# A two-layer graph network: the second projection for 16 of 25 tiles as three float32r products

## The chip, the cores and the metric

The kernel runs on one core of a Trainium2 chip. The metric is the device time of one execution in microseconds (us); lower is better. Engines: PE (TensorE, matmuls; PEld its weight loads), VectorE (DVE), ScalarE (ACT), POOL (GpSimd), SP (SyncE, which here only issues DMAs).

## The reference

Two graph layers over 3125 nodes with 1024 features and 50000 edges (sorted by destination), each followed by a residual sum and a layer norm. Layer 0 is graph attention, layer 1 a weighted graph convolution:

```python
# layer 0 (attention over edges and self loops, 4 heads of 256)
xp = (x @ W).reshape(N, H, C)
e = leaky_relu(a_src[src] + a_dst[dst], 0.2)
alpha = softmax of e over the edges of one dst
out = relu(segment_sum(xp[src] * alpha, dst) + bias)
x = layernorm(x + out)
# layer 1
c = edge_w * rsqrt(w_out[src] * w_in[dst])
xs = x * rsqrt(deg_out)[:, None]
agg = segment_sum(xs[src] * c[:, None], dst) * rsqrt(deg_in)[:, None]
out = relu(agg @ W + b)
x = layernorm(x + out)
```

Everything is float32.

## The kernel before

The nodes are padded to 25 tiles (NT) of 128; a tile is two windows of 64. The kernel projects first and then gathers: layer 1 is computed as y = (x1 scaled) @ W1, stored to DRAM as `y_rows`, and the rows of y are gathered per edge block and summed per window. In order of time: preparation and scores; the first projection (`project`, L582, to about 540 us); softmax values; the edge loop of layer 0 (about 610 to 1230 us: POOL gathers rows by indirect DMA, PE multiplies them by one-hot matrices, VectorE adds PSUM to `sums`); the node stage (about 1236 to 1629 us), which this change touches; the edge loop of layer 1 (about 1638 to 2222 us); the output stage.

The node stage is a software pipeline over tiles j, with each engine's order written out by hand and semaphores between them:

- SP: per step `load_x(j+2)` (L380: two DMAs of projected rows, one of x), `store_y(j-1)` (L396), `store_x1(j+1)` (L392). `store_y(j)` waits for `y_ready`, and from j = 2 for the clearing of tile j-2 (`sums_zero1`).
- ScalarE (loop at L824): `deviate(j+1)` (square root, L790), `take_y(j-1)` (L819, PSUM to `y_stage`, scaled, two halves), `normal0(j+1)` (L797, the normalised tile x1), `take_x1T(j+1)` (L813, transposed x1 from PSUM banks 4 and 5 into `x1T`, which lies in `hots`), `scale_self(j+3)` (L785, waits for the DMA of `load_x`).
- POOL: `add_bias(j+3)` (L489, 128x1024), then `clear_sums(j-2)` (L493), which zeroes the area of `sums` where the y tile lay, once it is stored.
- VectorE (loop at L1255): `spread_of(j+1)` and `normal_of(j+1)` (small steps, L1224 to L1234), then `mix0(j+2)`: four steps at L1243, one at L1250, and `measure` (L1213, L1216), which gives the moments. `mix0` waits for `add_bias`.
- PE: per tile `product(j, 0)`, `turn_x1(j+1)` (8 transposes, L690), `product(j, 1)`, `mix_moments(0, j+2)` (L681). A product is, per half c of 512 output columns, 8 matmuls over k:

```python
for k in range(KT):
    ins = pe.matmul(psum[:, 2 * b + c, :], x1T[b][:, k, :], Wt[:, k, c * 512:(c + 1) * 512],
                    start=(k == 0), stop=(k == KT - 1))
```

`Wt` holds W1 (4 MB) in this stage. `sums` is 2 x 25 cells of 522 columns; tile j's y is written into cells 2j and 2j+1 (`y_stage[j]`), whose sums `mix0(j)` has used up. `vals` holds small operands of the stage and is otherwise free. After the stage VectorE waits for all 25 clears and runs `edge_loop(1)`, whose `take_sums` (L1146) adds each visit's product from PSUM to `sums`; a window has about nine visits, in order of windows. POOL starts `gather_rows(1, ...)` after its last clear.

Of the kernel before, what the change touches and what calls it, by code (L numbers as in the profile page):

```python
# [14 lines left out]
P = 128  # L15
N = 3125
NT = -(-N // P)
NP = NT * P
D = 1024
KT = D // P  # L20
# [19 lines left out]
NV = 10  # L40
CELL = 512 + NV
# [38 lines left out]
def gnn_kernel(nc, xT, x_pairs, src_blocks, dst_blocks, w_blocks, W0, att_src, att_dst, bias0, W1, bias1, out):  # L80
    ctx = ExitStack()
    with ctx:
        def sb(name, shape, dt=F32):
            return ctx.enter_context(nc.sbuf_tensor(name, shape, dt))
# [15 lines left out]

        sums = sb("sums", [P, 2 * NT * CELL])
        Wt_all = sb("Wt", [P, KT * D])
        rows = sb("rows", [P, RING * D])
        vals = sb("vals", [P, SPREAD * NV])
        relT = sb("relT", [P, VPAD])
        wT = sb("wT", [P, SPREAD])
        hots = sb("hots", [P, 2 * BATCH * HOT])
# [37 lines left out]

        mix1 = [cut(rows, b * D, D) for b in range(4)]
# [29 lines left out]
        shifted = [mid(2) for _ in range(2)]  # L176

# [105 lines left out]
        for name in """vector_order consts ends_in W0_in att_in xT_in0 xT_in1 xT_in2 xT_in3 xT_in4 xT_scored  # L283
# [16 lines left out]
            x1_ready x1_turned x1T_ready product_ready y_ready x1_stored0 x1_stored1 y_stored0 y_stored1 sums_zero1  # L300
# [26 lines left out]
        def _(eng):  # L327
# [68 lines left out]
            def store_y(j):  # L396
                eng.wait_ge(s["y_ready"], j + 1)
                if j >= 2:
                    eng.wait_ge(s["sums_zero1"], j - 1)
                eng.dma_start(y_dram[j * P:(j + 1) * P, :], y_stage[j]).then_inc(s[f"y_stored{j % 2}"], 16)  # L400
# [49 lines left out]
        def _(eng):  # L450
# [46 lines left out]
            for j in range(-2, NT):  # L497
                if j + 3 < NT:
                    add_bias(j + 3)
                if j >= 2:  # L500
                    clear_sums(j - 2)
# [8 lines left out]
        def _(eng):  # L510
# [173 lines left out]
            def turn_x1(j):  # L684
                eng.wait_ge(s["x1_ready"], j + 1)
                if j >= 1:
                    eng.wait_ge(s["x1T_ready"], j)
                for w in range(2):
                    for cc in range(4):
                        ins = pe.transpose(bank[4 + w][:, cc * P:(cc + 1) * P], x1_out[j % 2][:, w * 512 + cc * P:w * 512 + (cc + 1) * P],  # L690
                                           ident[:, :])
                ins.then_inc(s["x1_turned"], 1)
# [10 lines left out]

            eng.wait_ge(s["self_ready"], 1)
# [4 lines left out]
            for j in range(NT):  # L709
                product(j, 0)  # L710
                if j + 1 < NT:
                    turn_x1(j + 1)
                product(j, 1)
                if j + 2 < NT:
                    mix_moments(0, j + 2)
# [9 lines left out]
        def _(eng):  # L725
# [81 lines left out]
            def take_x1T(j):  # L807
                eng.wait_ge(s["x1_turned"], j + 1)
                if j >= 2:
                    eng.wait_ge(s["product_ready"], 2 * (j - 1))  # L810
                to = x1T[j % 2].rearrange("p (f cc) (w d) -> p w cc f d", f=2, w=2)
                for w in range(2):
                    ins = a.copy(to[:, w], bank[4 + w].rearrange("p (cc f d) -> p cc f d", cc=4, f=2))  # L813
                ins.then_inc(s["x1T_ready"], 1)
# [9 lines left out]
            for j in range(-2, NT + 1):  # L824
# [7 lines left out]
                if j + 3 < NT:  # L832
                    scale_self(j + 3)

# [7 lines left out]
        def _(eng):  # L842
# [303 lines left out]
            def take_sums(layer, u):  # L1146
                wide = CELL if layer == 0 else 512
                j = eng.value_load(tile_of[0:1, u:u + 1], min_val=0, max_val=NW - 1)
                eng.wait_ge(s[f"rows_used{layer}"], RING + u + 1)
# [104 lines left out]

            for j in range(-2, NT - 1):  # L1255
                if j + 1 >= 0:
                    spread_of(0, j + 1)
                    normal_of(0, j + 1)
                if j + 2 < NT:
                    mix0(j + 2)  # L1260

            eng.wait_ge(s["sums_zero1"], NT)
# [68 lines left out]
```

## Time and profile before

| | |
|---|---|
| Median of 3 runs | 2358.51 us (2358.50 to 2361.65) |
| Profiled execution, its own time | 2357.44 us |
| Its span in the profile | 2355.6 us |
| PE busy | 1819.3 us (77%) |
| VectorE busy | 1443.4 us (61%) |
| POOL busy | 1342.5 us (57%) |
| ScalarE busy | 242.6 us (10%) |
| L700, matmuls of the second projection | 800 records, 355.2 us busy, mean 598 ns |
| Mean granted PE clock | 0.939 |

The span is the time between the first and the last instruction of one profiled execution; what the execution takes beside it is 1.8 us. Busy time of PE is summed from records whose ends are modelled, and consecutive matmuls overlap in them, so the time of a matmul is read from how far starts lie apart, or from a merged piece of n records divided by n. An fp32 matmul leaves two records here: the 400 matmuls of L700 are 800 records. In the lists by line, "idle before" is the time in which the engine did nothing ahead of such an instruction, and the name behind it is what ended the wait.

### The profile page before, as it was taken

The page shows a single profiled execution, that of the slowest core. Times are in us where ns is not written, and L with a number is a line of the kernel's source. Part 1 is how long each engine was busy: PE and PEld are TensorE (multiplying, and loading weights), DVE is VectorE, ACT ScalarE, POOL GpSimd, SP SyncE. Part 2 cuts the span into 40 slices and gives each one's busy share as a digit, 9 for nine tenths or more (in the row PEclk, how much of TensorE's full clock was granted, in tenths as well). Part 3 has the DMA queues.
Part 4 walks back from the last instruction along what each step waited for, and adds up shares of the span by engine and source line. Part 5 has one row for each costly group of instructions (what it writes and reads, how often), then busy time and mean ns, then how long its engine had stood idle before and what let it go on. Part 6 is the DMA issues. An engine that isn't in the chain of part 4 may idle for free.

```text
span 2355.6 us, 33058 instructions
## 1 busy us (share of the span) xinstructions
PE 1819.3 (77%) x9816; PEld 941.6 (40%) x9816; DVE 1443.4 (61%) x3055; ACT 242.6 (10%) x413; POOL 1342.5 (57%) x1244
## 2 busy tenths in 40 slices
PE   1979999993577777777777999998777777777510
PEld 0744554552455655655553444443111112121110
DVE  7265555557877777777775333331666666666697
ACT  0010000002100000000003333331000000000033
POOL 2067777771477777777762222222777777777400
PEclk9979999996799999999997999999999999999855
DMA  4714333423499999999985444443999999999886
GB/s 147 236 30 106 106 97 90 120 57 151 160 336 333 329 333 323 335 325 328 340 306 148 140 141 140 143 136 127 352 359 356 357 356 356 346 356 350 292 225 167
DMA packets 191488, 555.57 MB, mean 236 GB/s; under 512 B 46530, under 2 KB 49730, under 8 KB 191340
## 3 DMA queue, kind: packets, MB, share of 16 engines
q0 software_dynamic: 136576, 413.57, 49.7%
q1 hardware_dynamic: 46508, 121.84, 17.4%
q10 hardware_dynamic: 8256, 18.40, 2.1%
q8 instruction: 66, 1.08, 0.2%
q14 instruction: 82, 0.67, 0.1%
HBM read 550.55 MB, written 52.43 MB: 256 GB/s over the span
## 4 chain that ended last, share of the span: by engine, by line
PE 44%; DMA 25%; DVE 10%; issue 10%; POOL 9%; ACT 1%; POOLq 0%; DVEq 0%; SPq 0%; ACTq 0%
PE psum L700 14%; PE psum L588 14%; DMA rows<-y_rows,row_index 12%; DMA rows<-xp_rows,row_index 12%; POOL rows L472 8%; PE psum L653 5%; PE psum L660 4%; PE psum L548 2%; DVE vals L1213 1%; DVE rows L1278 1%; DVE sums L1069 1%; DVE sums L909 1%; PE psum L690 1%; PE psum L607 1%; PE psum L597 1%
## 5 line engine op out<-in xcount | busy, mean ns | idle before, releaser
L1153 DVE TENSOR_TENSOR sums<-sums,psum 128x522 f32 (+1 forms) x880 | 609.0, 692 | 381.5 <-PE psum L660 210.0
L472 POOL DMA_INDIRECT rows<-xp_rows,row_index x440 | 488.9, 1111 | 213.9 <-issue 99.4
L653 PE MATMUL psum<-rows,hots 128*64 128x256 f32 x3520 | 474.1, 394 | 156.8 <-DMA rows<-xp_rows,row_index 114.4
L660 PE MATMUL psum<-rows,hots 128*64 128x512 f32 x1760 | 459.5, 614 | 133.6 <-DMA rows<-y_rows,row_index 125.5
L472 POOL DMA_INDIRECT rows<-y_rows,row_index x440 | 445.0, 1011 | 136.8 <-issue 94.8
L465 POOL DMA_INDIRECT sums<-source_scores,row_index x296 | 310.7, 1050 | 172.7 <-issue 89.9
L700 PE MATMUL psum<-Wt,hots 128*128 128x512 f32 x800 | 355.2, 598 | 0.0
L588 PE MATMUL psum<-Wt,rows 128*128 128x512 f32 x800 | 352.1, 598 | 0.0
L653 PEld LDWEIGHTS psum<-rows,hots 128*64 128x64 f32 x3520 | 263.1, 138 | 213.1 <-issue 117.5
L660 PEld LDWEIGHTS psum<-rows,hots 128*64 128x64 f32 x1760 | 110.5, 136 | 482.5 <-DVE sums L1153 244.6
L588 PEld LDWEIGHTS psum<-Wt,rows 128*128 128x128 f32 x800 | 151.4, 192 | 181.2 <-issue 181.2
L489 POOL TENSOR_TENSOR rows<-rows,vals 128x1024 f32<-128x1024 f32 x25 | 58.9, 2356 | 279.8 <-ACT rows L785 279.8
L700 PEld LDWEIGHTS psum<-Wt,hots 128*128 128x128 f32 x800 | 149.3, 191 | 170.0 <-issue 170.0
L656 PEld LDWEIGHTS psum<-vals,hots 128*64 128x64 f32 x880 | 122.1, 139 | 59.1 <-issue 2.7
L1138 DVE TENSOR_TENSOR hots<-hots,vals 128x1024 f32<-128x1024 f32 x110 | 134.2, 1220 | 0.0
L1224 DVE TENSOR_TENSOR vals<-vals,psum 128x2 f32<-128x2 f32 x50 | 7.6, 153 | 205.0 <-PE psum L681 205.0
L681 PE MATMUL psum<-vals 128*128 128x4 f32 x100 | 22.3, 293 | 118.9 <-DVE vals L1216 118.9
L1129 DVE TENSOR_TENSOR hots<-iota_f,relT 128x256 f32<-128x256 f32 x220 | 92.3, 420 | 32.1 <-POOL sums L493 32.0
L656 PE MATMUL psum<-vals,hots 128*64 128x10 f32 x880 | 102.9, 190 | 0.0
L790 ACT ACTIVATE vals<-vals 128x2 f32<-128x2 f32 x50 | 10.1, 203 | 732.7 <-DVE vals L1226 732.7
L797 ACT ACTIVATE rows<-rows,vals 128x512 f32<-128x512 f32 x100 | 75.8, 807 | 31.2 <-DVE vals L1234 31.2
L1011 DVE TENSOR_SCALAR sums<-sums 128x128 bf16<-128x128 bf16 x450 | 76.8, 275 | 0.0
(214 smaller groups left out, 1150.4 us busy)
## 6 DMA issues: line engine op xcount, KB each, us to landing
rows<-x_pairs SPq DMA_DIRECT2D x50, 512.0 KB, 5.5
rows<-xT SPq DMA_DIRECT2D x40, 512.0 KB, 4.2
xp_rows<-rows ACTq DMA_DIRECT2D x25, 512.0 KB, 4.9
rows<-xp_rows SPq DMA_DIRECT2D x50, 256.0 KB, 4.8
x_pairs<-rows SPq DMA_DIRECT2D x25, 512.0 KB, 3.0
y_rows<-sums SPq DMA_DIRECT2D x25, 512.0 KB, 2.6
out<-rows SPq DMA_DIRECT2D x48, 256.0 KB, 3.3
Wt<-W SPq DMA_DIRECT2D x2, 4096.0 KB, 15.4
```

Of the source, the lines that this page charges most:

```text
L465: gp.indirect_dma_start(asT3[:, u, :], None, as_dram, bass.IndirectOffsetOnAxis(ap=row_index[:, u:u + 1], axis=0), bounds_check=NP - 1, oo ...
L472: gp.indirect_dma_start(row_ring[u % RING], None, table, bass.IndirectOffsetOnAxis(ap=row_index[:, u:u + 1], axis=0), bounds_check=NP - 1, ...
L588: ins = pe.matmul(bank[XP_BANKS[b % 2][c]][:, :], xT_ring[b][:, k, :], Wt[:, k, c * 512:(c + 1) * 512], start=(k == 0), stop=(k == KT - 1))
L653: pe.matmul(psum[f * WIN:(f + 1) * WIN, 2 * b, c * C:(c + 1) * C], hot_slots[:, slot, h * WIN:(h + 1) * WIN], row_ring[k][:, h * C:(h + 1) ...
L656: ins = pe.matmul(psum[0:WIN, 2 * b + 1, 0:NV], hot_slots[:, slot, H * WIN:], valv[:, u, :], start=True, stop=True)
L660: ins = pe.matmul(psum[f * WIN:(f + 1) * WIN, 2 * b, :], hot_slots[:, slot, 0:WIN], row_ring[k][:, f * 512:(f + 1) * 512], start=True, sto ...
L700: ins = pe.matmul(psum[:, 2 * b + c, :], x1T[b][:, k, :], Wt[:, k, c * 512:(c + 1) * 512], start=(k == 0), stop=(k == KT - 1))
L797: ins = a.activation(to[:, w * 512:(w + 1) * 512], source[:, w * 512:(w + 1) * 512], ACT.Identity, bias=shifted[b][:, w:w + 1], scale=rate ...
L1011: v.tensor_scalar(lo_hot[slot][:, u * P:(u + 1) * P], iota_b, lo_f[:, bass.ds(u0 + u, 1)], None, ALU.is_equal)
L1129: order.inc(v.tensor_tensor(hot, iota_f[:, 0:WIN].unsqueeze(1).broadcast_to([P, BATCH, WIN]), relT[:, u:u + BATCH].unsqueeze(2).broadcast_ ...
L1138: ins = v.tensor_tensor(hot_slots[:, at:at + BATCH, 0:H * WIN].rearrange("p s (h d) -> p s h d", h=H), hot.unsqueeze(2).broadcast_to([P, B ...
L1153: v.tensor_tensor(to, to, psum_flat[:, at:at + wide], ALU.add).then_inc(s[f"sums_taken{layer}"], 1)
```

## The change

For tiles j >= 9 (`WHOLE = 9`; 16 of 25) the product is made from float32r operands. ScalarE's copy into a float32r view rounds x1T to a high part; VectorE subtracts it from the PSUM values and gives the low part. The same is done once for W1: ScalarE copies `Wt[:, k]` to `W_high[k]`, eight blocks of 128x1024, one in each step j = 1 to 8, into the areas of `sums` whose y tiles 0 to 7 have been stored; VectorE subtracts them from W1 in place (`W_low`, over `Wt`) at step 9, when the last fp32 product is done. A tile is then low x high, high x high and high x low, 16 matmuls each, accumulated in the same two PSUM banks, with the transposes of the next tile after the second of the three. The clearing of the eight areas moves from POOL to the end of ScalarE's node stage (`sums_zero2`), and the first `take_sums` of layer 1 wait for them.

```diff
+WHOLE = 9
...
-        sums = sb("sums", [P, 2 * NT * CELL])
...
+        shapes = (("sums", 2 * NT * CELL), ("Wt", KT * D), ("rows", RING * D), ("vals", SPREAD * NV), ("relT", VPAD),
+                  ("wT", SPREAD), ("hots", 2 * BATCH * HOT))
...
+        sums_r, Wt_r, rows_r, vals_r, relT_r, wT_r, hots_r = (sb(n + "_parts", [P, size], F32R) for n, size in shapes)
...
+        x1T_high = [cut(hots_r, b * D, D).rearrange("p (k n) -> p k n", k=KT) for b in range(2)]
+        W_high = [cut(sums_r, k * 2 * CELL, D) for k in range(KT)]
+        W_low = [cut(Wt_r, k * D, D) for k in range(KT)]
...
+        x1T_low_at = mid_place[0]
+        mid(D)
+        x1T_low = cut(vals_r, x1T_low_at, D).rearrange("p (k n) -> p k n", k=KT)
...
                 if j >= 2:
-                    eng.wait_ge(s["sums_zero1"], j - 1)
+                    if j - 2 < KT:
+                        eng.wait_ge(s["W_high_ready"], j - 1)
+                    else:
+                        eng.wait_ge(s["sums_zero1"], j - 1 - KT)
...
-                if j >= 2:
+                if j >= 2 + KT:
                     clear_sums(j - 2)
...
+                if j - 1 >= WHOLE:
+                    eng.wait_ge(s["x1T_low_ready"], j - WHOLE)
...
+            def product_of_parts(j):
+                b = j % 2
+                eng.wait_ge(s["x1T_low_ready"], j - WHOLE + 1)
+                eng.wait_ge(s["y_ready"], j - 1)
+                eng.wait_ge(s["W_high_ready"], KT)
+                for k in range(KT):
+                    for c in range(2):
+                        ins = pe.matmul(psum[:, 2 * b + c, :], x1T_low[:, k, :], W_high[k][:, c * 512:(c + 1) * 512],
+                                        start=(k == 0), stop=False, skip_group_check=True)
+                ins.then_inc(s["x1T_low_used"], 1)
+                for k in range(KT):
+                    for c in range(2):
+                        pe.matmul(psum[:, 2 * b + c, :], x1T_high[b][:, k, :], W_high[k][:, c * 512:(c + 1) * 512],
+                                  start=False, stop=False, skip_group_check=True)
+                if j + 1 < NT:
+                    turn_x1(j + 1)
+                for k in range(KT):
+                    if j == WHOLE:
+                        eng.wait_ge(s["W_low_ready"], k + 1)
+                    for c in range(2):
+                        ins = pe.matmul(psum[:, 2 * b + c, :], x1T_high[b][:, k, :], W_low[k][:, c * 512:(c + 1) * 512],
+                                        start=False, stop=(k == KT - 1), skip_group_check=True)
+                ins.then_inc(s["product_ready"], 2)
...
-                product(j, 0)
-                if j + 1 < NT:
+                if j < WHOLE:
+                    product(j, 0)
                     turn_x1(j + 1)
-                product(j, 1)
+                    product(j, 1)
+                else:
+                    product_of_parts(j)
...
-                to = x1T[j % 2].rearrange("p (f cc) (w d) -> p w cc f d", f=2, w=2)
+                to = (x1T if j < WHOLE else x1T_high)[j % 2].rearrange("p (f cc) (w d) -> p w cc f d", f=2, w=2)
...
+                if 1 <= j <= KT:
+                    eng.wait_ge(s[f"y_stored{(j - 1) % 2}"], 16 * ((j - 1) // 2 + 1))
+                    a.copy(W_high[j - 1], Wt[:, j - 1, :]).then_inc(s["W_high_ready"], 1)
+
+            eng.wait_ge(s["product_ready"], 2 * NT)
+            for j in range(KT):
+                a.copy(sums[:, j * 2 * CELL:(j + 1) * 2 * CELL], zero1[:, :].broadcast_to([P, 2 * CELL])) \
+                    .then_inc(s["sums_zero2"], 1)
...
+                if layer == 1 and u % 2 == 0 and u < 2 * KT:
+                    eng.wait_ge(s["sums_zero2"], u // 2 + 1)
...
+            def cut_x1T(j):
+                eng.wait_ge(s["x1T_ready"], j + 1)
+                if j > WHOLE:
+                    eng.wait_ge(s["x1T_low_used"], j - WHOLE)
+                low = x1T_low.rearrange("p (f cc) (w d) -> p w cc f d", f=2, w=2)
+                high = x1T_high[j % 2].bitcast(F32).rearrange("p (f cc) (w d) -> p w cc f d", f=2, w=2)
+                for w in range(2):
+                    for f in range(2):
+                        ins = v.tensor_tensor(low[:, w, :, f], bank[4 + w].rearrange("p (cc f d) -> p cc f d", cc=4, f=2)[:, :, f],
+                                              high[:, w, :, f], ALU.subtract)
+                ins.then_inc(s["x1T_low_ready"], 1)
+
             for j in range(-2, NT - 1):
                 if j + 1 >= 0:
                     spread_of(0, j + 1)
                     normal_of(0, j + 1)
+                if j == WHOLE:
+                    for k in range(KT):
+                        if k == 0:
+                            eng.wait_ge(s["product_ready"], 2 * WHOLE)
+                            eng.wait_ge(s["W_high_ready"], KT)
+                        v.tensor_tensor(W_low[k], Wt[:, k, :], W_high[k].bitcast(F32), ALU.subtract).then_inc(s["W_low_ready"], 1)
                 if j + 2 < NT:
                     mix0(j + 2)
-
-            eng.wait_ge(s["sums_zero1"], NT)
+                if j + 1 >= WHOLE:
+                    cut_x1T(j + 1)
+
+            eng.wait_ge(s["sums_zero1"], NT - KT)
```

## Rows read from the trace of the kernel before

**Rows 1.** The page's part 2: 40 slices of 58.9 us, in tenths.
```profile
PE   1979999993577777777777999998777777777510
...
PEclk9979999996799999999997999999999999999855
```

**Rows 2.** The chain that ended last, in order: start us, us, what.
```profile
1256.48 9.53 PE psum L700 x16
...
1377.69 6.97 PE psum L700 x16
...
1384.66 0.87 PE psum L690 x8
...
1385.53 6.87 PE psum L700 x16
...
1392.52 6.97 PE psum L700 x16
```

**Rows 3.** Groups by line, 1245-1610 us: busy, mean ns | idle before, releaser.
```profile
L700 PE MATMUL psum<-Wt,hots 128*128 128x512 f32 x757 | 336.8, 598 | 0.0
...
L785 ACT ACTIVATE rows<-rows,vals 128x256 f32<-128x256 f32 x96 | 40.9, 496 | 36.1 <-DMA rows<-xp_rows 35.9
```

**Rows 4.** Timeline, a tile's period and a late load: start, us, engine, line.
```profile
1377.55 7.11 PE L700 MATMUL psum<-Wt,hots 128*128 128x512 f32 x16
...
1378.47 0.20 ACT L790 ACTIVATE vals<-vals 128x2 f32<-128x2 f32 x1 [3.66 <-DVE vals L1226]
...
1378.58 1.25 ACT L819 ACTIVATE sums<-psum,fsrc 128x512 f32<-128x512 f32 x2
...
1378.91 0.16 DVE L1234 SCALAR_TENSOR_TENSOR vals<-psum,vals 128x2 f32<-128x2 f32 x1
...
1379.72 1.51 ACT L797 ACTIVATE rows<-rows,vals 128x512 f32<-128x512 f32 x2
...
1381.62 1.30 SPq L385 DMA_DIRECT2D rows<-xp_rows  x2
...
1384.50 1.04 PE L690 MATMUL psum<-ident,rows 128*128 128x128 f32 x8
...
1385.57 1.07 ACT L813 COPY hots<-psum 128x512 f32<-128x512 f32 x2 [4.34 <-PE psum L690]
...
1387.85 1.70 ACT L785 ACTIVATE rows<-rows,vals 128x256 f32<-128x256 f32 x4 [1.20 <-DMA rows<-xp_rows]
...
1389.63 2.35 POOL L489 TENSOR_TENSOR rows<-rows,vals 128x1024 f32<-128x1024 f32 x1 [11.40 <-ACT rows L785]
...
1393.72 1.66 DVE L1243 SCALAR_TENSOR_TENSOR sums<-sums,vals,rows 128x256 f32<-128x256 f32 x4
...
1398.01 0.25 DVE L1216 BATCH_NORM_AGGREGATE vals<-vals 128x2 f32<-128x6 f32 x2
...
1566.89 1.70 ACT L785 ACTIVATE rows<-rows,vals 128x256 f32<-128x256 f32 x4 [2.26 <-DMA rows<-xp_rows]
```

**Rows 5.** Timeline of PE in the first projection, where bf16 matmuls stand.
```profile
222.34 0.97 PE L597 MATMUL psum<-vals 128*128 128x100 bf16 x18
```

**Rows 6.** Window at the stage's first product; granted clock behind POOL's column.
```profile
1256.00:1260.00 4.00, 4.00 (x7) 1.93 (x8) 0.47 (x3) 0.07 (x1) 0.00 (x0) 0.50 0.95 202
```

**Rows 7.** Groups by line and shape, whole kernel: the nearest VectorE instructions.
```profile
L1153 DVE TENSOR_TENSOR sums<-sums,psum 128x512 f32 x440 | 302.4, 687 | 216.0 <-PE psum L660 210.0 <-DVE sums L1153 5.0 <-issue 0.5
...
L1138 DVE TENSOR_TENSOR hots<-hots,vals 128x1024 f32<-128x1024 f32 x110 | 134.2, 1220 | 0.0
...
L1025 DVE TENSOR_TENSOR vals<-psum,sums 128x300 f32<-128x300 f32 x50 | 21.2, 465 | 77.8 <-PE psum L602 77.7 <-DVE sums L1019 0.2
```

**Rows 8.** Timeline at the end of the stage: PE, ScalarE, VectorE.
```profile
1607.86 20.77 PE L700 MATMUL psum<-Wt,hots 128*128 128x512 f32 x48
...
1628.66 0.69 ACT L819 ACTIVATE sums<-psum,fsrc 128x512 f32<-128x512 f32 x1 [6.18 <-PE psum L700]
...
1633.43 0.42 DVE L1129 TENSOR_TENSOR hots<-iota_f,relT 128x256 f32<-128x256 f32 x1 [32.04 <-POOL sums L493]
```

More of the change, by code:

```diff
@@ L99, in gnn_kernel @@
         psum_flat = psum[:, :, :].rearrange("p b n -> p (b n)")
-        sums = sb("sums", [P, 2 * NT * CELL])
[L102 to L107, printed above, removed]
+        shapes = (("sums", 2 * NT * CELL), ("Wt", KT * D), ("rows", RING * D), ("vals", SPREAD * NV), ("relT", VPAD),
+                  ("wT", SPREAD), ("hots", 2 * BATCH * HOT))
+        with ExitStack() as first_names:
+            sums, Wt_all, rows, vals, relT, wT, hots = (first_names.enter_context(nc.sbuf_tensor(n, [P, size], F32))
+                                                        for n, size in shapes)
+        sums_r, Wt_r, rows_r, vals_r, relT_r, wT_r, hots_r = (sb(n + "_parts", [P, size], F32R) for n, size in shapes)
         row_index = sb("row_index", [P, VPAD], I32)
@@ L299, in gnn_kernel @@
             moments_ready0 moments_mixed0 variance0 deviation0 normal_ready0
-            x1_ready x1_turned x1T_ready product_ready y_ready x1_stored0 x1_stored1 y_stored0 y_stored1 sums_zero1
+            x1_ready x1_turned x1T_ready product_ready x1T_low_ready x1T_low_used W_high_ready W_low_ready y_ready x1_stored0 x1_stored1 y_stored0 y_stored1 sums_zero1 sums_zero2
             x1_in0 x1_in1 x1_in2 x1_in3 x1_free moments_ready1 moments_mixed1 variance1 deviation1 normal_ready1
```

## The prediction

> **What bounds the kernel now.** I read the slices first, to see which engine is full and when [rows 1]. PE is at nine tenths in slices 22 to 27, roughly 1250 to 1610 us, which is the stage with the second projection and the granted clock is full there. The chain that ended last says the same in detail [rows 2]: per tile it is a piece of 6.87 us and one of 6.97 us of L700, and from one tile to the next 14.83 us pass (1377.69 to 1392.52), the rest being transposes and one small matmul. L700 has 0.0 us of idle time before it, while ScalarE waits for loads [rows 3]. So in this stage a shorter product comes straight off the end time, until another chain is longer. The edge stage after it is on the gather DMAs, and nothing in it is edited but some waits.
>
> **The product.** A product of one tile is 16 matmuls of 512 columns and shows as 32 records: 16 records are 6.87 us, so a record is 0.4294 us and a matmul 0.859 us. At the full clock, 2.4 GHz, 512 columns at one a cycle are 0.2133 us; the matmul is four such passes, two to a record, with 3 ns over. The bf16 row shows that a single-pass instruction really runs at a column a cycle with its weights loaded beside it: 18 matmuls of 100 columns in 0.97 us are at most 54 ns each, and 100 columns are 42 ns [rows 5]. No row shows a float32r product. Its bounds are the half record, 0.2147 us, and the whole record, 0.4294 us. I take the half, because the change computes three of the products of halves that four passes would make, and because the one-record fp32 instruction there is, the transpose, takes 0.87/8 = 0.109 us with its own weight load [rows 2]: two passes of 128 columns alone would fill that, with no room for a load that isn't beside them. Then a tile of `product_of_parts` is 48 x 0.2147 = 10.31 us against 32 x 0.4294 = 13.74 us: 3.43 us less, on the path, for the 16 tiles 9 to 24: -54.9 us. The period of a tile would be 14.83 - 3.43 = 11.40 us.
>
> The page "FP8 and Floating Point Precision" of the Trainium skill (TensorE Precision Notes) says that true FP32 is four passes over high and low parts, and this agrees with the four passes of the row; by it the saving is the same one pass in four.
>
> **Does the chain around the product follow?** I measure one period from the first matmul of a tile, S = 1377.55 [rows 4]. Normalisation's small steps end at +1.52, the normalised tile is ready at +3.68, SP issues the two loads by +5.37, transposes run +6.95 to +7.99, ScalarE's copy ends at +9.09, `scale_self` runs +10.30 to +12.00, POOL's bias add ends at +14.43. `mix0` up to the last aggregate takes 4.54 us (1393.72 to 1398.26). In the new order the transposes come after two of three products, at 6.87 us of PE work, so all these offsets stay and only what follows the transposes is shorter: 3.43 us in place of 6.87 us. Three loops result.
> (a) Turned tile to next product: copy ends +9.09, then the new `cut_x1T`, four subtracts of 256 columns from PSUM. Bounds: four of the `mix0` steps take 1.66 us; four at the 512-column price from PSUM would take 4 x 0.687 = 2.75 us. The 300-column row from PSUM, 0.465 us [rows 7], is nearest; with 256 columns and a little overlap I take 1.7 us. The low part is ready at +10.85, against the +11.40 at which PE comes: hidden, 0.5 us to spare. At 2.75 us it would be +11.9 and cost 0.5 us a tile.
> (b) VectorE's own order: the bias add ends at +14.43, which is +3.03 of the next period; `mix0` ends at +7.57; the cut is due at +9.15. Hidden, with 1.6 us to spare.
> (c) Tile ready, SP, DMA, ScalarE, tile ready. Loads issued after the tile is stored reach ScalarE 6.62 us later in this period, `scale_self` is 1.70, then square root, `take_y` and normalisation 2.76 with 0.05 between: 11.13 us. ScalarE's mean wait for that load is 35.9/23 = 1.56 us [rows 3], 0.35 more than in this period, so the mean loop is 11.48 us against PE's 11.40. This is as long as the product. A drift of 0.08 us a tile eats into the 3.3 us between tile ready and the transposes, and into the 1.6 us of (b), first after many tiles; with scatter I charge 1.5 us for the stage (0 to 3).
> Nothing is gained below these: PE's passes are a floor.
>
> **One tile out of line.** At loop step 9 VectorE makes the low parts of W1 ahead of `mix0(11)`: eight subtracts of 128x1024, each like the 1.22 us row [rows 7], 9.8 us from +1.52, to +11.3. The products with the low W1 start at +7.9 and take the eight blocks at 0.43 us each; the last is wanted at +10.9, so PE waits 0.4 us there. Queued behind them on VectorE are `mix0(11)`, to +15.8, and only then `cut_x1T(10)`, to +17.5. PE needs that for tile 10 at +11.40: +6.1 us once, the 0.4 among it (its wait for the moments, to +15.8, is covered by this). If the eight overlap a little it is 5.6. After that much idle time PE's clock may fall. The first product of the stage took 9.53 us for a usual 6.87 [rows 2], with a granted clock of 0.50 at its start [rows 6], that is 1.2 GHz, after PE had mostly waited: +2.66 us is the upper bound, 0 the lower; I take the middle, 1.3. The page "TensorE: Matmul & The Clock Gate" of the Trainium skill (Loop structure matters more than you think) says that PE idle between bursts starts the next one cold; by it this sum would hold the full 2.7.
>
> **Small edits.** The high parts of W1: eight ScalarE copies of 128x1024, about 1.1 us each (two of the 0.59 us copies from PSUM as a bound), one a tile in steps 1 to 8, behind `scale_self`, where +12.00 leaves 3.7 us to the next period's square root at +15.7. Its wait for the stored y is over by then (issued at +2.3). Nothing. SP's `store_y` waits for these copies or for POOL's clears of tiles done a period before; loads behind it on SP are not held. POOL clears 17 areas in place of 25, off the path, and the two last ones remain where they were. The eight other areas are zeroed by ScalarE after the last product, some 1.1 us each, in order, while y is stored and the first rows are gathered; VectorE begins the edge loop 4.8 us after PE's last matmul [rows 8], its first sums are only due when rows have come, and it needs one more area for every two visits. Nothing. Only `take_y(24)` loses its head start: both halves now follow the last matmul, 1.25 in place of 0.69 us [rows 4, 8]: +0.6.
>
> **Sum**, against the profiled execution's own 2357.44 us: -54.9 + 6.1 + 1.3 + 0.6 + 1.5 = -45.4, so 2312.0. The median of the runs is 1.1 above that execution, so 2313.1; I say 2313.0.
>
> **Rivals.**
> 1. The loops bind. If the load's delay is what one period shows, a wait of 2.26 us in place of 1.56 [rows 4], loop (c) is 12.2 us: +0.8 for 15 tiles less some 1.6 of slack, +10.4; a cut at its upper bound gives about the same (+0.5 x 16 = 8). Then PE has a gap in every tile and the time is 2323; both together, 2331. For it: the loop is as long as PE's period. Against: the slack.
> 2. Weight loads come out into the open, and the change is slower. Every float32r product needs a load of 128 columns of weights, and there are 768 of them in place of 512 loads behind records of twice the length. If a load cannot run beside a 512-column pass, a product is up to 0.2147 + 0.109 = 0.324 us, a tile 15.5 us, +1.8 x 16 = +29, with 1 us left of the wait at tile 10 and the 0.6 of the end: 2389. It decides from 0.274 us a product ((13.74 - 9.5/16)/48). Against it: today's record is 0.4294 for 0.4267 us of columns, so its load is hidden; of the bf16 row's 54 ns only 12 are left for a load; the transposes' 0.109 us hold a load and 0.053 us of columns. The page "TensorE: Matmul & The Clock Gate" of the Trainium skill (Part 3, What overlaps and what doesn't) says that loads overlap running matmuls only in other row groups, which would be this rival; the rows speak against it.
> 3. The change doesn't do what it says: float32r goes through in two passes, or 4-byte columns stream at half rate. Then a tile is 48 x 0.4294 = 20.6 us, +6.87 x 16 = +110: 2468. For it only that no row shows this type.
>
> **Chances.** Forecast 0.72, between 2305 (no clock loss, no drift, full overlap) and 2320; rival 1 0.13; rival 2 0.06; rival 3 0.05; 0.03 for a time below 2305; 0.01 for a load exposed in part, near the 0.274 us of rival 2. The range is 2304 to 2331: it takes in the forecast and rival 1, and leaves out 0.15. About 0.2% is what a measurement of this kernel can tell from no change. Faster 0.88, same 0.01, slower 0.11.
>
> **What would show it.** Right: matmuls of the new function spaced 0.215 us; 11.4 us from tile to tile after tile 10, with PE's idle time near zero; one PE gap of 5 to 6 us before tile 10, ended by VectorE's cut, behind `mix0(11)` behind the eight subtracts; ScalarE's wait for the load gone or near it; the edge stage as long as before. Wrong: spacing of 0.32 or 0.43; a gap in every tile before the low product (loop a or b) or before the transposes (loop c); the edge loop's first sums waiting for zeroed areas. The prediction falls if the spacing isn't near 0.215, or if the gaps sum to more than 15 us.

## The result and the profile after

| | before | changed kernel |
|---|---|---|
| Median | 2358.89 us, 4 runs (2358.5 to 2361.65) | 2334.86 us, 4 runs (2334.41 to 2336.37) |
| Span of the profiled execution | 2355.6 us | 2332.5 us |

The ratio is 0.9897, 95% interval 0.988 to 0.9914. The kernel became faster by 24.0 us where 45.9 were forecast, and 2334.86 lies above the range, which ended at 2331.

In the profile after, the function line numbers have moved: the fp32 product is L712 (was L700), the three products are L723 (low x high), L728 (high x high) and L736 (high x low), the load is L392 (L385), `scale_self` L823 (L785), the bias add L499 (L489), the clear L503 (L493), `mix0` L1291 and L1298 (L1243, L1250), `cut_x1T` L1311. The groups by line of the stage, 1245 to 1610 us, answer to [rows 3]; the columns are the same:

```profile
L712 PE MATMUL psum<-Wt,hots 128*128 128x512 f32 x288 | 128.7, 601 | 0.0
L723 PE MATMUL psum<-sums_parts,vals_parts 128*128 128x512 f32 x256 | 66.6, 414 | 6.5 <-DVE vals_parts L1311 6.3
L736 PE MATMUL psum<-Wt_parts,hots_parts 128*128 128x512 f32 x256 | 63.4, 399 | 0.0
L728 PE MATMUL psum<-sums_parts,hots_parts 128*128 128x512 f32 x256 | 62.2, 395 | 0.0
...
L728 PEld LDWEIGHTS psum<-sums_parts,hots_parts 128*128 128x128 f32 x256 | 48.1, 188 | 11.3
...
L823 ACT ACTIVATE rows<-rows,vals 128x256 f32<-128x256 f32 x92 | 39.3, 498 | 71.3 <-DMA rows<-xp_rows 71.3
...
L1311 DVE TENSOR_TENSOR vals_parts<-psum,hots_parts 128x256 fp32r<-128x256 f32 x64 | 22.3, 411 | 23.3 <-ACT hots_parts L851 23.2 <-issue 0.2
```

The three products are busy 192 us; the load on which ScalarE waits, 35.9 us in all before, is now waited for during 71.3 us. The chain that ended last answers to [rows 2]. First the last fp32 product and what follows it:

```profile
1383.16 6.87 PE psum L712 x16
1392.42 8.03 DVE Wt_parts L1324 x7
1402.07 3.26 DVE rows L1298
1408.28 5.53 PE psum L723 x16
1413.82 3.72 PE psum L728 x16
1418.41 3.73 PE psum L736 x16
```

Three things stand there: VectorE's eight subtracts with `mix0(11)` behind them, in the place of PE's work; a first product of tile 10 at 5.53 us; and then the second and third, 16 matmuls each, at 3.72 and 3.73. That is 0.2328 us a matmul, not 0.2147. Further on the chain leaves PE altogether, where before it was nothing but L700 and the transposes:

```profile
1494.53 5.58 DMA rows<-xp_rows
...
1500.13 1.72 ACT rows L823 x4
...
1501.92 2.41 POOL rows L499
...
1504.36 0.07 DVE sums L1291
...
1505.52 1.27 DVE sums L1291 x3
1506.80 0.24 SPq L392
...
1507.08 6.31 DMA rows<-xp_rows
```

PE's low product starts, by the timeline, at 1390.01 (tile 9), 1408.28, 1422.11, 1434.36, 1446.61, 1458.85, 1471.31, 1485.06, 1498.46, 1511.31, 1524.29, 1536.82, 1550.13, 1563.90, 1578.03 and 1591.71 us (tile 24). So a tile takes 12.25 us when PE is fed (tiles 11 to 13), tile 9 takes 18.27, tile 10 13.83, tiles 14 to 22 take 12.46 to 14.13, 119.18 us together. The last product ends at 1603.05.

What happens in such a later tile is in the timeline (start us, us, engine, line):

```profile
1493.68 2.07 SPq L392 DMA_DIRECT2D rows<-xp_rows  x2
...
1500.13 1.71 ACT L823 ACTIVATE rows<-rows,vals 128x256 f32<-128x256 f32 x4 [5.38 <-DMA rows<-xp_rows]
...
1501.92 2.40 POOL L499 TENSOR_TENSOR rows<-rows,vals 128x1024 f32<-128x1024 f32 x1 [9.16 <-ACT rows L823]
...
1504.26 1.05 POOL L503 COPY sums<-zero 128x1044 f32<-128x1044 f32 x1
1504.36 2.43 DVE L1291 SCALAR_TENSOR_TENSOR sums<-sums,vals,rows 128x256 f32<-128x256 f32 x4 [2.03 <-POOL rows L499]
1505.39 0.33 SPq L410 DMA_DIRECT2D y_rows<-sums  x1
1505.76 0.43 SPq L401 DMA_DIRECT2D x_pairs<-rows  x1
...
1506.23 2.06 SPq L392 DMA_DIRECT2D rows<-xp_rows  x2
```

Follow it down from 1493.68: SP issues the load, ScalarE starts on it at 1500.13, POOL adds the bias at 1501.92, then clears at 1504.26, to 1505.31; at 1505.39 SP issues the store of y, at 1505.76 that of x1, and at 1506.23 the next load: 12.55 us round. Between 1430 and 1600 us the load's own piece of the chain is 5.0 to 6.8 us long, and a round is longer with it: where it is 6.31 us, a round from one bias add to the next takes 13.3 us. PE feels this through VectorE's order: the cut of tile j+1, for which the low product waits, stands behind `mix0(j+2)`, and that waits for the bias add. SP's own waits name the partner, in the stretch 1400 to 1600 us (line waited at, us in total, times, longest us; L409 is the `wait_ge` on `sums_zero1` in `store_y`):

```profile
SPq L409 <- POOL sums L503: 115.7, 13, 10.8
SPq L410 <- ACT sums L857: 33.3, 4, 14.1
```

### The profile page after: what moved, and what is told of

Read it like the earlier page. It is cut to its first block, busy times and chain, and to the rows that moved or that the text cites. A ratio compares the mean times of both kernels' runs of the same rounds, so it can differ in the third digit from the quotient of the medians.

```text
span 2332.5 us, 33650 instructions
## 1 busy us (share of the span) xinstructions
PE 1779.2 (76%) x10072; PEld 990.9 (42%) x10072; DVE 1485.8 (64%) x3127; ACT 256.4 (11%) x429; POOL 1333.5 (57%) x1236
## 4 chain that ended last, share of the span: by engine, by line
PE 36%; DMA 29%; DVE 12%; issue 11%; POOL 9%; ACT 2%; SPq 0%; POOLq 0%; DVEq 0%; ACTq 0%
PE psum L598 14%; DMA rows<-y_rows,row_index 13%; DMA rows<-xp_rows,row_index 13%; POOL rows L482 7%; PE psum L712 5%; PE psum L670 5%; PE psum L663 5%; DMA rows<-xp_rows 3%; PE psum L558 2%; DVE vals L1261 2%; DVE rows L1346 1%; POOL rows L499 1%; DVE sums L1291 1%; DVE sums L1115 1%; DVE sums L955 1%
## 5 line engine op out<-in xcount | busy, mean ns | idle before, releaser
L499 POOL TENSOR_TENSOR rows<-rows,vals 128x1024 f32<-128x1024 f32 x25 | 59.5, 2381 | 275.8 <-ACT rows L823 275.8
L712 PE MATMUL psum<-Wt,hots 128*128 128x512 f32 x288 | 128.7, 601 | 0.0
L691 PEld LDWEIGHTS psum<-vals 128*128 128x128 f32 x100 | 21.9, 257 | 137.8 <-DVE vals L1264 109.5
L712 PEld LDWEIGHTS psum<-Wt,hots 128*128 128x128 f32 x288 | 54.0, 193 | 61.2 <-issue 61.2
```

The costliest lines, as they stand in the source:

```text
L499: gp.tensor_tensor(part, part, bias_w, ALU.add).then_inc(s["self_made"], 1)
```

## The experiments

All kernels are read in the profile by PE's low product: the time from one tile's to the next, and from tile 9's to tile 24's. The experiments ran in three groups, each on one chip with the kernel before beside them; its medians were 2357.86 us (7 runs; e1 to e4), 2362.79 (9; e5 to e8) and 2359.96 (17; e9 to e12), each spread over 13 to 16 us, so the periods say more than the totals.

| run | edit | tile 9 to 10 | 10 to 11 | 11 to 24 | 9 to 24 | median us | ratio to before |
|---|---|---|---|---|---|---|---|
| changed kernel | | 18.27 | 13.83 | 169.6 | 201.70 | 2334.86 | 0.9897 |
| e10 | the same again | 18.36 | 14.23 | 167.5 | 200.13 | 2338.23 | 0.9900 (0.988 to 0.992) |
| e1 | store's wait | 16.25 | 14.94 | 159.1 | 190.26 | 2330.29 | 0.9877 (0.9856 to 0.9898) |
| e12 | e1 again | 18.34 | 13.78 | 159.1 | 191.18 | 2329.22 | 0.9862 (0.984 to 0.9885) |
| e4 | clear a tile earlier | 18.27 | 14.46 | 159.1 | 191.79 | 2333.36 | 0.9884 (0.9861 to 0.9907) |
| e2 | third product cut short | 16.25 | 13.84 | 167.5 | 197.63 | 2336.06 | 0.9898 (0.9877 to 0.992) |
| e3 | one bank at a time | 16.25 | 13.58 | 167.7 | 197.48 | 2340.18 | 0.9918 (0.9893 to 0.9943) |
| e5 | e1, 256 columns | 18.36 | 14.57 | 162.3 | 195.19 | 2337.74 | one run |
| e7 | e1, 64 weights | 18.35 | 13.79 | 157.5 | 189.64 | 2336.62 | one run |
| e6 | e1, bf16 parts | 18.07 | 13.58 | 148.2 | 179.88 | 2323.65 | 0.983 (0.9795 to 0.9864) |
| e8 | e1, low W1 in halves | 14.40 | 13.83 | 159.6 | 187.82 | 2324.43 | 0.984 (0.9816 to 0.9863) |
| e9 | e1, e6 and e8 together | 14.18 | 13.08 | 149.1 | 176.39 | 2313.73 | 0.9804 (0.978 to 0.9827) |

### e1: the store of y doesn't wait for POOL's clear

```diff
                     else:
-                        eng.wait_ge(s["sums_zero1"], j - 1 - KT)
+                        eng.wait_ge(s[f"y_stored{j % 2}"], 16 * (j // 2))
```

> SP's store of y tile j (j from 10 on) waits for the store of tile j-2 itself in place of POOL's clear behind it; nothing else. Theory (loop over POOL): from tile 13 on each tile is set by load, scale_self, bias add, clear, SP's store of y, next load, which is 12.55 us and more, while PE needs 12.25; the wait gone, PE's gaps of together 8.9 us go and the time is about 2326. Rival (ScalarE and VectorE are late by themselves, through slower loads and VectorE held up beside POOL): the gaps stay, 2335.

Every tile from 11 to 22 takes 12.24 to 12.26 us, and the last period is 12.10. The chain of the stretch 1440 to 1480 us is PE alone:

```profile
by line: PE psum L736 33.2%; PE psum L723 31.7%; PE psum L728 27.9%; PE psum L702 6.5%; PE psum L691 1.2%
...
1454.28 0.12 PE psum L691 x2
1454.40 3.81 PE psum L723 x16
1458.20 3.72 PE psum L728 x16
1461.93 0.87 PE psum L702 x8
1462.80 3.72 PE psum L736 x16
1466.53 0.12 PE psum L691 x2
```

The gaps of tiles 14 to 22 are gone: it was this wait. ScalarE and VectorE were not late by themselves. The median, 2330.29 us, is 4 us above the expected one: in this profile tile 9 only begins at 1398.56 us, 8.6 later than in the changed kernel's, so parts that the edit doesn't touch differ as much as the stage does. The next two runs settle it on one chip.

Around tile 10, where the edit does nothing, e1 still differs from the changed kernel: 16.25 and 14.94 us in place of 18.27 and 13.83. The first is VectorE beside POOL (last section); the second is PE's clock, as the low product of tile 10 takes 6.67 us here in place of 5.53:

```profile
1414.81 6.67 PE psum L723 x16
```

### e12 and e10: the same against the changed kernel on one chip

> The changed kernel with the store's wait changed, again, beside the changed kernel on one chip. Theory: 12.25 us for every tile from 11 on and 9 to 11 us less than the changed kernel in the stage, 0.4% of the whole.

> The changed kernel itself on the chip of this call, to set the others against. Gaps before the low product of some nine tiles as before, tile 9 to tile 24 some 200 us; 2335.

Tile 9 to tile 24 is 191.18 against 200.13 us, and the medians differ by 9.0 us (2329.22 and 2338.23). Periods of e12 are again 12.24 to 12.25; e10 has tiles between 12.37 and 14.44 where the wait holds them.

### e4: the wait stays, the clear comes a tile earlier

```diff
-                if j + 3 < NT:
-                    add_bias(j + 3)
                 if j >= 2 + KT:
                     clear_sums(j - 2)
+                if j + 3 < NT:
+                    add_bias(j + 3)
```

> POOL clears tile j-2 ahead of the bias add of tile j+3 in place of behind it, so the clear that SP's store waits for is done a tile earlier; the wait stays. Loop over POOL: gaps gone as without the wait, about 2326. Rival (it isn't this wait): 2335.

The periods from tile 11 on are those of e1, and SP's wait for the clear falls from 115.7 us to 0.5 (stretch 1410 to 1580 us, in which it is 115.7 in the changed kernel too; columns as above):

```profile
SPq L410 <- ACT sums L857: 118.6, 13, 14.1
SPq L401 <- ACT rows L835: 13.8, 13, 1.1
SPq L409 <- POOL sums L503: 0.5, 1, 0.5
```

So it isn't the wait as such but its place: POOL's clear of tile j-2 stood behind the bias add of tile j+3, and with it behind the very load that SP issues after that store. The median, 2333.36 us, is above the expected 2326 with runs from 2328.86 to 2337.36: the whole doesn't separate e4 from the changed kernel, the stage does.

### e2: PE's work made shorter under the loop

The matmuls of high x low are issued for k = 0 only.

```diff
-                for k in range(KT):
-                    if j == WHOLE:
-                        eng.wait_ge(s["W_low_ready"], k + 1)
-                    for c in range(2):
-                        ins = pe.matmul(psum[:, 2 * b + c, :], x1T_high[b][:, k, :], W_low[k][:, c * 512:(c + 1) * 512],
-                                        start=False, stop=(k == KT - 1), skip_group_check=True)
+                if j == WHOLE:
+                    eng.wait_ge(s["W_low_ready"], KT)
+                for c in range(2):
+                    ins = pe.matmul(psum[:, 2 * b + c, :], x1T_high[b][:, 0, :], W_low[0][:, c * 512:(c + 1) * 512],
+                                    start=False, stop=True, skip_group_check=True)
```

> Leaves out 14 of the 16 matmuls of high x low per tile (part of the computation is missing), so PE's own period falls from 12.25 to about 9.2 us. Theory (loop over POOL): the period stays near 12.9 us, S24 comes about 3 us earlier and the last product is 3 us shorter: about 2328. Rival (PE still bounds the stage): 3.1 us a tile for 15 tiles, 2289.

From tile 11 to 24 a tile takes 167.5/13 = 12.9 us, as with the full product, though PE needs 3.3 us less for it. SP waits for the clear as it does in the changed kernel (stretch 1420 to 1600 us):

```profile
SPq L409 <- POOL sums L503: 116.1, 13, 11.9
```

So this loop sets the pace, at about 12.9 us, and a PE that needs less doesn't change it. The expected 2328 was too low: 2336.06 us, within the scatter of the changed kernel's own medians.

### e11: the same wait in the kernel before

```diff
-                    eng.wait_ge(s["sums_zero1"], j - 1)
+                    eng.wait_ge(s[f"y_stored{j % 2}"], 16 * (j // 2))
```

> The kernel before with only the store's wait changed. Theory (that loop needs some 12.3 to 13.4 us, so at 14.83 us a tile it has slack): period 14.83 us, no change, 2358. Rival (it held some tiles there too): faster by more than 0.2%.

2359.05 us, ratio 1.000 (0.9986 to 1.0013), and 14.83 us a tile (1439.77 to 1454.60). At 14.83 us the loop has slack; the shorter product uncovered it.

### e3, e5, e7, e6: what a float32r matmul costs

e3 runs each product bank by bank (the loops over k and c exchanged in all three).

> Each of the three products runs its eight matmuls of one PSUM bank after another in place of two banks in turn. Theory (the 18 ns over a pass are the weight load of a single-pass instruction): spacing stays 0.2325 us, time 2335. Rival (the change of bank costs them): spacing 0.2147 us, PE's period 11.4, and as the loop over POOL then holds from the start, only some 3 to 5 us are seen: 2331.

The spacing stayed, 3.72 us for 16, and the loop over POOL with it. The bank isn't it.

e5, with the store's wait changed, makes each matmul as two:

```diff
-                    for c in range(2):
-                        ins = pe.matmul(psum[:, 2 * b + c, :], x1T_low[:, k, :], W_high[k][:, c * 512:(c + 1) * 512],
-                                        start=(k == 0), stop=False, skip_group_check=True)
+                    for c in range(2):
+                        for q in range(2):
+                            ins = pe.matmul(psum[:, 2 * b + c, q * 256:(q + 1) * 256], x1T_low[:, k, :],
+                                            W_high[k][:, c * 512 + q * 256:c * 512 + (q + 1) * 256],
+                                            start=(k == 0), stop=False, skip_group_check=True)
...
```

> The kernel with the store's wait changed, and each float32r matmul of 512 columns made as two of 256 (96 a tile). It measures what the 18 ns over a pass of 512 columns are. Theory L (a matmul waits for its own weight load, a record of 0.188 us that starts with the matmul before it, and 0.045 us more): spacing stays 0.2325 us at 256 columns, a tile takes 22.3 us and the whole about 2500. Rival F (a fixed 18 ns for each instruction): spacing 0.125, a tile 12.0 us, the whole about 2344. Rival R (4-byte columns run 8% slower): spacing 0.116, time as without the split, 2330.

e7, with the store's wait changed, uses 64 of the 128 weight columns, so half of the rows of y are left out for these tiles:

```diff
-                        ins = pe.matmul(psum[:, 2 * b + c, :], x1T_low[:, k, :], W_high[k][:, c * 512:(c + 1) * 512],
+                        ins = pe.matmul(psum[0:WIN, 2 * b + c, :], x1T_low[:, k, 0:WIN], W_high[k][:, c * 512:(c + 1) * 512],
...
```

> The kernel with the store's wait changed; the float32r matmuls use 64 of the 128 weight columns, so only half of the rows of y are computed for these tiles. Theory L: the load's record is shorter (0.136 us for 64 columns in the edge stage), so spacing falls to 0.215 us. Rivals F and R: spacing stays 0.2325 us.

e6, with the store's wait changed, keeps the parts in bf16:

```diff
-        x1T_high = [cut(hots_r, b * D, D).rearrange("p (k n) -> p k n", k=KT) for b in range(2)]
-        W_high = [cut(sums_r, k * 2 * CELL, D) for k in range(KT)]
-        W_low = [cut(Wt_r, k * D, D) for k in range(KT)]
+        x1T_high = [cut(hots, b * D, D // 2).bitcast(BF16).rearrange("p (k n) -> p k n", k=KT) for b in range(2)]
+        W_high = [cut(sums, k * 2 * CELL, D // 2).bitcast(BF16) for k in range(KT)]
+        W_low = [cut(sums, k * 2 * CELL + D // 2, D // 2).bitcast(BF16) for k in range(KT)]
...
-        x1T_low = cut(vals_r, x1T_low_at, D).rearrange("p (k n) -> p k n", k=KT)
+        x1T_low = cut(vals, x1T_low_at, D // 2).bitcast(BF16).rearrange("p (k n) -> p k n", k=KT)
```

> The kernel with the store's wait changed, and the four parts held in bf16 in place of float32r: the same 48 matmuls of 512 columns, with 2-byte operands; the low parts keep fewer bits. Theory L: weight loads of bf16 are short (0.096 us in the first projection), so spacing falls to 0.215 us, PE's period to 11.4 us and the time by up to 13.6 us, if no other loop of about 11.5 us holds: 2317 to 2322. Rival F: spacing 0.2325 and 2330. Rival R: 0.215 as in L.

One line of the chain of each, the high x high product of a tile (start us, us, matmuls behind the x). Of e5 (256 columns):

```profile
1438.46 3.77 PE psum L731 x32
```

of e7 (64 weight columns):

```profile
1438.87 3.69 PE psum L728 x16
```

of e6 (bf16):

```profile
1438.40 3.45 PE psum L728 x16
```

| operands | us a matmul |
|---|---|
| float32r, 128 weights, 512 columns | 3.725/16 = 0.2328 |
| float32r, 128 weights, 256 columns | 3.77/32 = 0.1178 |
| float32r, 64 weights, 512 columns | 3.69/16 = 0.2306 |
| bf16, 128 weights, 512 columns | 3.45/16 = 0.2156 |

From the first two, 256 columns are 0.1150 us, 0.449 ns each, and 3 ns are left for an instruction (by the tile periods, 12.49 against 12.25 us for 48 more instructions, it is 5). A fixed cost (rival F) would have given 0.125 at 256 columns, a wait for the weight load (theory L, mine) 0.2325; both are out. The rate of the columns is what differs: 0.449 ns in float32r against (0.2156 - 0.003)/512 = 0.415 ns in bf16. Fewer weight columns give back 2 ns of the 17. e6 narrows the weights and the streamed operand together; that the weights aren't it is read from e5 and e7. Why 4-byte columns run 8% slower in a single-pass product, and not in the two-pass records of fp32 (0.4294 us for 1024 column passes), stays open.

### e8: VectorE's queue at tile 10

With the store's wait changed, `cut_W(0)` makes the low parts of the first 512 columns behind the cut of tile 9, `cut_W(1)` the others at step 9.

```diff
+            def cut_W(c):
+                half = slice(c * 512, (c + 1) * 512)
+                for k in range(KT):
+                    eng.wait_ge(s["W_high_ready"], k + 1)
+                    v.tensor_tensor(W_low[k][:, half], Wt[:, k, half], W_high[k].bitcast(F32)[:, half], ALU.subtract) \
+                        .then_inc(s["W_low_ready"], 1)
...
                 if j == WHOLE:
+                    eng.wait_ge(s["product_ready"], 2 * WHOLE)
+                    cut_W(1)
...
                     cut_x1T(j + 1)
+                if j == WHOLE - 1:
+                    eng.wait_ge(s["product_ready"], 2 * WHOLE - 1)
+                    cut_W(0)
```

> The kernel with the store's wait changed, and the low parts of W1 made in two halves of 512 columns: the first eight as soon as the first half of product 8 has read them, behind the cut of tile 9, the others at step 9. Theory (tile 10 waits only for VectorE's queue: 8 subtracts, mix0(11), cut): about 4.9 us of the queue move into VectorE's idle time, tile 9 to tile 10 takes some 13.3 us in place of 16.3, and PE starts tile 10 at the full clock (12.25 in place of 14.9 us): 5 us less than with the wait alone, about 2325. Rival (the wait at tile 10 is for ScalarE or loads): 2330.

Tile 9 to 10 is 14.40 us in place of 16.25 and 18.3: the wait at tile 10 is VectorE's queue. It isn't the expected 13.3, for the first eight subtracts took 7.05 us and the other eight, the same work, 4.91; POOL's bias add ran beside the first. And tile 10 was still slow, at 13.83 us: PE's pause is shorter, but its low product again took 5.53 us, with a granted clock of 0.66 between 1418 and 1423 us, which is 1.2 GHz for most of that stretch. The timeline of e8:

```profile
1399.50 7.05 DVE L1319 TENSOR_TENSOR Wt_parts<-Wt,sums_parts 128x512 fp32r<-128x512 f32 x8
...
1400.18 2.82 POOL L499 TENSOR_TENSOR rows<-rows,vals 128x1024 f32<-128x1024 f32 x1 [11.10 <-ACT rows L823]
...
1407.56 4.91 DVE L1319 TENSOR_TENSOR Wt_parts<-Wt,sums_parts 128x512 fp32r<-128x512 f32 x8
...
1416.83 1.38 DVE L1311 TENSOR_TENSOR vals_parts<-psum,hots_parts 128x256 fp32r<-128x256 f32 x4
...
1418.27 5.53 PE L723 MATMUL psum<-sums_parts,vals_parts 128*128 128x512 f32 x16 [0.92 <-DVE vals_parts L1311]
```

### e9: all three edits

e1, e6 and e8 in one kernel.

> Store's wait changed, parts in bf16, low parts of W1 in halves: the three edits together. Theory (spacing by the type, tile 10 by VectorE's queue, gaps by the loop over POOL; they add up): period 11.37 us, tile 9 to tile 10 about 14.4, tile 9 to tile 24 some 176 us in place of 201.7, the whole 2316 to 2320 where the changed kernel takes 2335. Rival (with PE this short the loop over loads and ScalarE binds): periods near 11.9 us and 2325.

2313.73 us (2307.74 to 2317.53), ratio 0.9804: faster than the kernel before by 46 us and than the changed kernel on the same chip (e10) by 24.5, and 2 us below the range expected. Tile 9 to 24 is 176.39 us, as added up. From tile 11 on six of the periods are longer than 11.4 us, the longest 11.84: so near PE's 11.37 us the loads begin to show (ScalarE waits 23.6 us for them between 1430 and 1570 us), but they don't set the pace. The bf16 parts keep fewer bits of x1 and W1 than the float32r parts do.

## Why the prediction was wrong

The terms of the sum, each against the profile after:

| term | predicted | measured |
|---|---|---|
| products, 16 tiles | -54.9 | 14.83 - 12.25 = 2.58, x 16 = -41.3 |
| wait at tile 10 | +6.1 | 18.27 - 12.25 = +6.0 |
| clock after it | +1.3 | 13.83 - 12.25 = +1.6 |
| clock at tile 23 | - | 13.68 - 12.10 = +1.6 |
| loops | +1.5 | 119.18 - 9 x 12.25 = +8.9 |
| `take_y(24)` | +0.6 | 1608.45 - 1603.05 = 5.4 in place of 4.8: +0.6 |
| sum | -45.4 | -22.6 |

The spans differ by 23.1. At tile 23 the low product took 5.54 us with a granted clock of 0.66 (1578 to 1583 us), after the 14.13 us of tile 22 in which PE had waited; e1 has 12.10 us there, so this is the loop's doing too, and it costs 10.5 us in all (169.6 against 159.1 from tile 11 to 24). Two steps failed.

The one that is larger in this table is a term of the wrong size: "I take the half, because the change computes three of the products of halves that four passes would make". The half record, 0.2147 us, held for bf16 (0.2156 in e6) but a float32r matmul takes 0.2328. Over the 16 tiles that is 13.6 us (0.85 each). The argument went from a pass of fp32 to a pass of another type; the lower of two bounds was taken as the value, and the range's other terms didn't allow for 8% of it.

The second is a loop that was left out: "SP's `store_y` waits for these copies or for POOL's clears of tiles done a period before; loads behind it on SP are not held", and "POOL clears 17 areas in place of 25, off the path". The clear is indeed of a tile long stored, but on POOL it stands behind the newest bias add. In loop (c) I followed the load to ScalarE and back to SP through the normalised tile, and not through POOL. The rows of before would have given it: from the load's issue at 1381.62 to the end of POOL's add, 1391.98 [rows 4], are 10.36 us; a clear is about 1.06, and the store, the x1 store and the next issue are 0.84 in the timeline above, so 12.3 us with a load as quick as that one and no wait in it. That is less than 14.83 and more than 11.40. e11 shows the slack before, e1 and e4 that it held after, e2 that it held when PE needed less. It reached PE by the path of loop (b), bias add, `mix0`, cut, and used up the 1.6 us to spare there. Its +8.9 us are what it costs above PE's 12.25; had a product been 0.2147, it would have cost nearly the whole difference to 12.9, by an estimate from e2 some 20 us (13 tiles of 1.5). So the two failures aren't independent: with the loop in place a matmul of 0.2147 us would have saved little more than one of 0.2328. Rival 1 had the right outcome, a gap before the low product in tile after tile, for loops that weren't the one; its 2323 and 2331 us are below the measured time, as they hold the low price of a product.

What held: the stage was on PE, and the product's saving came off the end; `cut_x1T` (four subtracts, 1.38 to 1.42 us, 1.7 taken) is hidden where the loop doesn't hold it back; and the queue on VectorE at tile 10 was the mechanism given. That its price agreed, 6.0 us for 6.1, is luck: the eight subtracts took 9.17 us and not 9.8, `mix0(11)` lost 2.0 us beside POOL in one instruction (below), so that tile 10 began at +18.27 and not at +17.5, and PE was due at +12.25 and not at +11.40. In e1, e2 and e3, where `mix0(11)` lost nothing, tile 10 began at +16.25 and the wait was 4.0. ScalarE's copies of W1 (1.03 us) and the zeroing (7.78 us for eight) cost nothing: VectorE's first sum was not held. One reading was off by a slice, with no effect: PE's nine tenths are slices 23 to 27 [rows 1], 1296 to 1590 us.

Rival 2 fell: at 0.2328 us, and with 188 ns loads beside every matmul, loads run next to a pass. The page "TensorE: Matmul & The Clock Gate" of the Trainium skill (Part 3, What overlaps and what doesn't) says that loads overlap running matmuls only in other row groups; here both use all rows, and e5's 0.1178 us for a load of 128 columns of weights and 256 columns shows that they overlap all the same. Rival 3 fell with it. On the clock: the low product of tile 10 took 5.53 us in place of 3.81, with a granted clock of 0.69 between 1408 and 1414 us, that is in part 1.2 GHz, after PE had stood idle for 4.7 us. The page "TensorE: Matmul & The Clock Gate" of the Trainium skill (Loop structure matters more than you think) says that PE which waits long between matmuls runs the next ones cold, and the trace agrees. The cost varies from run to run: the period of tile 10 is 1.3 us too long in e3, 1.5 in e12, 1.6 here, 2.0 in e10 and 2.7 in e1. The prediction's upper bound was reached, and its middle, 1.3, was a choice and no reading.

## What to carry to other kernels

When a bound engine's work gets shorter, walk each loop through every queue that it touches, and add up the rows: every semaphore on which SP waits ahead of a load counts, with all that is queued before the instruction that raises it. A loop of 12.3 us is invisible at 14.8 us and is the pace at 11.4. And a pass of one operand type isn't the price of another: if no row shows the type, let the range hold its bounds, or price the change for a rate some per cent worse.

## What the runs showed of the hardware that wasn't expected

- A single-pass float32r matmul streams a column in 0.449 ns, a bf16 one in 0.415 (e5, e6), both with a granted clock of 1.00 (2.4 GHz).
- VectorE can be held while POOL runs an elementwise instruction, and for all of it. In the timeline of the changed kernel an instruction of 1.23 us took 3.25, and in e8 one of two elements a partition took 2.29 (0.16 elsewhere):

```profile
1401.77 2.47 POOL L499 TENSOR_TENSOR rows<-rows,vals 128x1024 f32<-128x1024 f32 x1 [12.79 <-ACT rows L823]
1402.07 3.25 DVE L1298 SCALAR_TENSOR_TENSOR rows<-sums,rows 128x1024 f32<-128x1024 f32 x1
```

```profile
1418.20 2.38 POOL L499 TENSOR_TENSOR rows<-rows,vals 128x1024 f32<-128x1024 f32 x1 [15.20 <-ACT rows L823]
...
1418.31 2.29 DVE L1273 TENSOR_TENSOR vals<-vals 128x2 f32<-128x2 f32 x1
```

In the tile shown above the four steps at L1291 take 2.43 us in place of 1.66, with POOL's clear starting 0.1 us ahead of them. In these cases the one that started second is the one that is long. In e1 VectorE's instruction started 0.1 us before POOL's and kept its 1.23 us, and POOL's took 3.32 in place of 2.35; e2 and e3 have the same order and 3.21 and 3.42 us. In e4 and e5, where POOL started 0.2 and 0.1 us ahead, VectorE's instruction took 3.25 and 3.34. That order is the 2 us between the 16.25 and the 18.3 of the table:

```profile
1410.63 1.23 DVE L1298 SCALAR_TENSOR_TENSOR rows<-sums,rows 128x1024 f32<-128x1024 f32 x1
1410.74 3.32 POOL L499 TENSOR_TENSOR rows<-rows,vals 128x1024 f32<-128x1024 f32 x1 [13.58 <-ACT rows L823]
```

Not every instruction is held. The lines that were (L1273, L1291, L1298, and L1319 in e8) read two tensors from SBUF; in the changed kernel's stage the reciprocal (L1281) stood beside POOL 13 times and took its 0.17 us each time, and L1282, which reads PSUM, its 0.16. This is read from the traces and was not tried by an experiment.
- SP's two issues of the load took 2.07 us in place of 1.30 in those tiles, and each of the two ended 0.25 us after the end of one of VectorE's instructions (L1291, then L1298). The profile's chain therefore has VectorE ahead of the load, but the kernel has no wait there: `load_x` waits for the mixing of a tile a round earlier. The cause wasn't tried.
